# VectorE makes the last four rows of one head's sums in place of GpSimd

### What is the reference?

```python
sim = jnp.einsum('pbnhd,hkpd->pbnhk', q, keys_p)
scores, idx = jax.lax.top_k(sim, K)                  # K = 8 of 32, on both sides
all_scores = (scores[0][..., :, None] + scores[1][..., None, :]).reshape(b, s, NH, K * K)
...
sc, pk = jax.lax.top_k(all_scores, K)
indices = jnp.take_along_axis(all_idx, pk, axis=-1)
...
hmid = jax.nn.sigmoid(sc) * jax.nn.gelu(hmid, approximate=False)
return jnp.einsum('bnhk,bnhkd->bnd', hmid, wu)
```

### Which lines change?

GpSimd's sum for the eighth head covers rows 0 to 27 of 32. VectorE makes rows 28 to 31 (128 elements per partition) at the start of its work on a tile, behind the normalisation where there is one and ahead of the eight mask operations. The operation is an addition of two SBUF operands of which both are broadcast, as GpSimd's is.

```diff
+        POOL_ROWS = [NK] * (PH - 1) + [NK - 4]
...
                 for h in range(PH):
                     pool.wait_ge(S("tc"), t * PH + (h + 1))
-                    pool.tensor_tensor(Z[:, h].rearrange("p (i j) -> p i j", i=NK),
-                                       sim[:, q % 2, h, 0, :].unsqueeze(2).to_broadcast([P, NK, NK]),
-                                       sim[:, q % 2, h, 1, :].unsqueeze(1).to_broadcast([P, NK, NK]),
+                    n = POOL_ROWS[h]
+                    pool.tensor_tensor(Z[:, h].rearrange("p (i j) -> p i j", i=NK)[:, 0:n],
+                                       sim[:, q % 2, h, 0, 0:n].unsqueeze(2).to_broadcast([P, n, NK]),
+                                       sim[:, q % 2, h, 1, :].unsqueeze(1).to_broadcast([P, n, NK]),
                                        ALU.add).then_inc(S("z_pool"), 1)
...
                 dve.wait_ge(S("tk_done"), t + 1)
+                n = POOL_ROWS[PH - 1]
+                dve.tensor_tensor(Z[:, PH - 1].rearrange("p (i j) -> p i j", i=NK)[:, n:NK],
+                                  sim[:, q % 2, PH - 1, 0, n:NK].unsqueeze(2).to_broadcast([P, NK - n, NK]),
+                                  sim[:, q % 2, PH - 1, 1, :].unsqueeze(1).to_broadcast([P, NK - n, NK]),
+                                  ALU.add).then_inc(S("mark"), 1)
                 for h in range(PH):
                     k = t * PH + (h + 1)
                     dve.wait_ge(S("sg_done"), k + RING)
```

### Where does the old version spend its time?

The page is one execution under the profiler, slowest core; times in us unless marked ns, Lnnn a source line. Parts: engine busy times, 40 slices in busy tenths (PEclk is TensorE's granted clock), DMA queues, the critical chain, the costliest instruction groups (busy, mean ns, idle before and its releaser), DMA issues.

```text
span 1592.0 us, 22591 instructions
## 1 busy us (share of the span) xinstructions
PE 1254.2 (79%) x6854; PEld 975.3 (61%) x6854; DVE 1212.2 (76%) x2307; ACT 798.2 (50%) x1147; POOL 836.9 (53%) x548
## 2 busy tenths in 40 slices
PE   4967788758989999997775678877877878888773
PEld 2535555546778999984443556655656667666673
DVE  4464464579958989875778545579999999999996
ACT  2563334522422223224555144477777877787853
POOL 0074433129822111106664100099999998999994
PEclk9976766767987899878888599989999988999986
DMA  7012131173563444301111200000000000000001
GB/s 231 4 40 47 45 65 42 26 195 104 176 162 84 106 100 118 89 16 45 38 40 33 70 0 0 0 1 1 1 1 1 0 0 0 0 0 1 1 1 53
DMA packets 176444, 77.14 MB, mean 48 GB/s; under 512 B 111421, under 2 KB 166629, under 8 KB 175973
## 3 DMA queue, kind: packets, MB, share of 16 engines
q1 hardware_dynamic: 170104, 62.91, 15.6%
q0 software_dynamic: 4496, 10.76, 2.2%
q10 hardware_dynamic: 1760, 2.49, 0.5%
HBM read 49.06 MB, written 27.07 MB: 48 GB/s over the span
## 4 chain that ended last, share of the span: by engine, by line
PE 39%; DVE 28%; ACT 11%; issue 10%; POOL 5%; SPq 3%; DMA 2%; ACTq 1%; DVEq 1%; POOLq 0%
DVE RW L798 8%; DVE RF L1799 5%; ACT bank L666 4%; PE bank L558 4%; PE bank L1173 4%; PE bank L1104 3%; DVE RP L770 3%; PE bank L1161 2%; PE bank L545 2%; POOL xs_d L956 2%; DVE RP L767 2%; PE bank L1270 2%; PE bank L535 2%; PE bank L488 2%; PE bank L1086 2%
## 5 line engine op out<-in xcount | busy, mean ns | idle before, releaser
L439 POOL TENSOR_TENSOR RW<-RW 128x1024 f32<-128x1024 f32 x256 | 495.1, 1971 | 177.1 <-ACT RW L648 148.5
L798 DVE SCALAR_TENSOR_TENSOR RW<-RW,RP,bank 128x1024 f32<-128x1024 f32 x256 | 313.5, 1277 | 21.3 <-ACT bank L666 20.9
L666 ACT ACTIVATE bank<-RW 128x1024 f32<-128x1024 f32 x256 | 260.5, 1027 | 61.8 <-DVE RW L798 59.9
L558 PEld LDWEIGHTS bank<-con,RW 128*128 128x128 f32 x2048 | 240.8, 147 | 67.6 <-DVE RW L798 34.4
L558 PE MATMUL bank<-con,RW 128*128 128x128 f32 x2048 | 266.8, 284 | 18.0 <-DVE RW L798 13.9
L1799 DVE SCALAR_TENSOR_TENSOR RF<-RV,small,RF 128x512 f32<-128x512 f32 x208 | 184.2, 886 | 6.3
L545 PE MATMUL bank<-RK 128*128 128x128 f32 x512 | 89.0, 345 | 89.0 <-DVE RK L786 89.0
L545 PEld LDWEIGHTS bank<-RK 128*128 128x128 f32 x512 | 81.8, 251 | 113.0 <-issue 85.1
L997 POOL TENSOR_TENSOR RW<-RH,con 128x1024 f32<-128x1024 f32 x16 | 41.1, 2568 | 188.9 <-PE bank L1216 109.3
L956 POOL DMA_INDIRECT xs_d<-RW,slot x64 | 65.6, 1025 | 98.5 <-DVE slot L1715 82.1
L964 POOL TENSOR_TENSOR RP<-RK,con 128x512 f32<-128x512 f32 x32 | 41.1, 1290 | 127.9 <-PE bank L1086 66.5
(11 more groups left out here) (258 smaller groups left out, 2517.2 us busy)
## 6 DMA issues: line engine op xcount, KB each, us to landing
RW<-in_w SPq DMA_DIRECT2D x78, 256.0 KB
xs_d<-RS SPq DMA_DIRECT2D x1, 4992.0 KB, 17.6
RH<-xs_d SPq DMA_DIRECT2D x39, 128.0 KB, 2.5
ys_d<-RH SPq DMA_DIRECT2D x39, 128.0 KB, 2.4
klv_d<-RA SPq DMA_DIRECT2D x8, 512.0 KB, 5.3
RH<-klv_d SPq DMA_DIRECT2D x16, 256.0 KB, 3.4
RA<-in_x SPq DMA_DIRECT2D x4, 512.0 KB, 6.1
gram_d<-RA SPq DMA_DIRECT2D x8, 256.0 KB, 3.3
```

What stands on the lines that cost most here:

```text
L439: pool.tensor_tensor(Z[:, h].rearrange("p (i j) -> p i j", i=NK), sim[:, q % 2, h, 0, :].unsqueeze(2).to_broadcast([P, NK, NK]), sim[:, q ...
L558: mm = pe.matmul(pb[2 + e // 4][:, (e % 4) * P:(e % 4 + 1) * P], Z[:, h, e * P:(e + 1) * P], ident, start=(h == 0 and e % 4 == 0), stop=(h ...
L666: act.activation(SG[:, h % RING, :], Z[:, h, :], ACT.Sigmoid).then_inc(S("sg_done"), 1)
L798: dve.scalar_tensor_tensor(Z[:, h, :], Z[:, h, :], t8[:, q % 2, h, 7:8], SG[:, h % RING, :], ALU.is_ge, ALU.mult).then_inc(S("mk_done"), 1)
```

### How long did it take before?

| What | Value |
|---|---|
| median of 3 runs | 1594.68 us |
| lowest and highest run | 1590.19 and 1598.33 us |
| profiled execution, its own time | 1593.85 us |
| profiled execution, its span | 1592.0 us |
| VectorE busy | 1212.2 us (76%) |
| GpSimd busy | 836.9 us (53%) |
| TensorE busy (matmul) | 1254.2 us (79%) |
| ScalarE busy | 798.2 us (50%) |

### Faster or slower?

Run time went up by 1.4%.

| Kernel | Median | Runs | Lowest to highest | Ratio to before, 95% interval |
|---|---|---|---|---|
| before | 1592.43 us | 4 | 1586.92 to 1598.33 us | |
| with the change | 1615.55 us | 4 | 1609.36 to 1619.25 us | 1.0141 (1.0089 to 1.0192) |

What follows compares the result with a forecast made beforehand. VectorE was taken to bound the memory's loop: 38 to 48 us added, less 11 us of slack and about 10 us of shrinking waits, leaves some 22 us; 1594.7 + 22 = 1617 us, range 1600 to 1638 us.

Steps and rivals of the forecast that it cites:

- VectorE sets the pace of the loop, and GpSimd doesn't: Expert memory's loop: VectorE sets the pace; GpSimd, nearly as full, is ahead of its readers and waited 25.2 us for TensorE.
- the 16.5 us of the forecast: Memory's loop: a tile of about 16.5 us, from 490 us over 238/8 tiles, holding eight GpSimd sums of 1.97 us.
- The addition takes about 0.2 us by itself and 1.2 to 1.5 us with the stand, 38 to 48 us in all: VectorE, ahead of the mask pass: 0.2 us of work, but standing until GpSimd's running sum ends; 38 to 48 us in 32 tiles.
- At its place it is issued 2.4 us after the candidate addition and ends two GpSimd sums after it: New addition in three tiles of four: comes 2.4 us after the candidate addition ended, so ends two GpSimd sums after it.
- Behind the normalisation, in one tile of four, it stands as well: New addition in the fourth tile: comes right behind the normalisation, within the expected 1.2 to 1.5 us more per tile.
- 11 us of VectorE's slack are used up: Mask pass: VectorE's 11.0 us of waits for ScalarE in some 30 tiles, all its slack, go from the added time.
- About 10 us come back because other waits shrink: VectorE in the loop: about 10 us go from the added time because GpSimd's phase shifts and other waits shrink.
- The other side, GpSimd's pace limiting the loop with 8 us to gain: Memory's loop: GpSimd's pace limits, the new addition rarely waits, 8 us come through, 1587 us; faster by over 0.5% given 6%.

### Why was the prediction right?

The main cause: VectorE's new addition of 128 elements has both inputs in SBUF and waits for GpSimd's running sum to end. It took 1.39 us per tile where 0.28 us is its own time, on the engine that sets the loop's pace. The time went from 1592.43 to 1615.55 us, and the memory's loop, from the start of its first mask operation to the end of its last, grew by 26.0 us, from 515.2 to 541.2 us. With one of the two inputs moved to PSUM and the addition just ahead of the first mask operation, it took 0.28 to 0.29 us every time and the kernel 1586.37 us; with both inputs in SBUF at that same place the kernel took 1621.21 us.

- **VectorE sets the pace of the loop, and GpSimd doesn't.** Right. With GpSimd's shorter sum alone, and no addition on VectorE, the loop took 513.9 us against 515.2. GpSimd's waits for TensorE from 1085 to 1575 us came to 52.0 us in the change and to 44.0 us with the sums whole and the same addition on VectorE: what the shorter sum saved became waiting. The tile is 16.1 us (515.2 us over 32), not the 16.5 us of the forecast, whose stretch reached 11 us beyond the loop's end; GpSimd's eight sums of 1.97 us are even closer to filling it.
- **The addition takes about 0.2 us by itself and 1.2 to 1.5 us with the stand, 38 to 48 us in all.** Right. It took 0.28 us unhindered and 1.42 us in the median tile, 1.39 us on average, 43.4 us in the loop.
- **At its place it is issued 2.4 us after the candidate addition and ends two GpSimd sums after it.** Right. In one tile the candidate addition (VectorE's 512 sums for the thresholds) ended at 1287.41 us, the new one was issued at 1289.79 and ended at 1291.21; GpSimd's sums began at 1286.82, 1289.15 and 1291.02. The same holds, to 0.02 us, in 24 of the 32 tiles.
- **Behind the normalisation, in one tile of four, it stands as well.** Right in part: it took 1.78 us there in five tiles of seven, but 0.28 us in the two where the normalisation itself had been issued later and had taken 1.81 us. By then GpSimd's eighth sum had ended (at 1206.81 us, with the addition issued at 1207.02), and no sum was running.
- **11 us of VectorE's slack are used up.** Right: its waits for ScalarE ahead of the mask pass fell from 11.0 to 0.2 us in 1085 to 1575 us, and its idle time in the whole loop fell by 11.2 us.
- **About 10 us come back because other waits shrink.** Too much, and given without a reason that a row shows: the candidate addition gave back 2.0 us in the loop. The overlap of successive VectorE operations, which the sum left out, gave some 2.6 us, and smaller differences 1.7 us. So 43.4 - 11.2 - 2.0 - 2.6 - 1.7 = 26 us, where the forecast was 22 us.
- **The other side, GpSimd's pace limiting the loop with 8 us to gain.** Ruled out as far as the runs can tell: with GpSimd's eighth sum shortened and nothing added on VectorE the kernel took 1586.42 us, 0.9981 of before, interval 0.9953 to 1.0009, and the loop was 1.3 us shorter.

The mechanism was forecast rightly; that the forecast of 1617 us came within 1.5 us is partly luck. The loop lost 4 us more than the sum said, and single executions of the changed kernel lie between 1609.36 and 1619.25 us.

The Trainium skill, page "SBUF — State Buffer", section "SBUF: two separate sides", says that VectorE and GpSimd share one pair of SBUF ports as an exclusive lock held for a whole instruction, and that a VectorE operation with two SBUF inputs needs it against a GpSimd operation that reads SBUF. The runs here agree: the addition took 0.28 us with a PSUM input, and with two SBUF inputs it took 1.42 us in the median tile and ended 0.18 to 0.19 us after GpSimd's next sum began. The page also says that the one that starts first gets the pair. By the starts in the trace one run differs: with the same addition moved some 0.6 us earlier, between the two multiplications, it was issued 0.04 us after a sum's record began and yet went first: it took 0.28 us, as in all 32 tiles, that sum took 2.09 us, and the kernel took 1594.66 us. At what point of its record a sum takes the pair no run shows.

### What carries over to other kernels?

Before work is moved from GpSimd to VectorE, ask which of the two sets the pace, and whether the new VectorE operation reads two tiles from SBUF while GpSimd works. If it does, its price is the rest of GpSimd's running instruction: here 1.1 us in most tiles, 1.5 us in some and nothing where no sum ran, for an addition whose own time is 0.28 us. In a profile that price stands in the operation's own duration and not among the waits; compare the shortest and the median duration of one line. If such an operation is needed, give it a PSUM input or put it where GpSimd's instructions change over, and measure the loop: in three runs the same number of elements took 0.28 to 0.29 us, but the loop changed by -0.3 us with a PSUM input ahead of the mask pass, by +2.7 us with one between the two multiplications, and by +8.1 us there with two SBUF inputs.

### What did the runs show of the hardware?

- I had not expected a place so near by to be free of the stand. After an operation that has stood for GpSimd, VectorE's next ones come at a fixed distance from the start of a GpSimd sum: the candidate addition took anything from 1.13 to 2.35 us in the change, and the new one still came 0.63 or 0.64 us after a sum's start in 24 tiles. At 1.77 us after the end of the candidate addition (both inputs in SBUF) the new one never stood, 278 to 286 ns in 32 tiles; at 2.37 us it took 1.42 us.
- The cost runs both ways: the sum during which the candidate addition was served took 2.37 us, where the next one took 1.90 us.
- Two tiles as inputs are not the only case. The normalisation reads one tile from SBUF, with a scale and a shift per partition, and writes SBUF. It took 0.54 us ahead of the loop, where no sum ran, and 1.55 us in the median, and inside the loop of the kernel before it ended 0.28 or 0.29 us after the end of a GpSimd sum all seven times.
- The whole time of one kernel spreads by some 16 us (1582.41 to 1598.33 us for the kernel before), while the loop's length in one profile each of three kernels without a standing addition (before, GpSimd's shorter sum alone, and the PSUM input ahead of the mask pass) was 513.9, 514.9 and 515.2 us. For a change to one stage, that stage's length in the trace looks like the finer measure; how far it varies between executions of one kernel no run shows.
